# A graph network of two layers: the layer's weight moves from the rows that are gathered to the rows that are summed

**Profile.** One profiled execution on the slowest core, in us unless ns is written; L12 is line 12 of the kernel. 1 busy time (PEld: TensorE's weight loads), 2 busy tenths in 40 slices (PEclk: granted clock), 3 DMA queues, 4 the chain that ended last, 5 costly groups with the idle time before them and its releaser, 6 DMA issues.

```text
span 2845.9 us, 38972 instructions
## 1 busy us (share of the span) xinstructions
PE 2422.7 (85%) x7439; PEld 1055.5 (37%) x7439; DVE 2277.2 (80%) x4586; ACT 556.6 (20%) x1926; POOL 1928.0 (68%) x2014
## 2 busy tenths in 40 slices
PE   5899999958998899998998887888888888888886
PEld 2377777723333333333333332222222222222222
DVE  7799999947788788888878876777777777877776
ACT  2366666611111111111111111000000000000000
POOL 1035655667777777777777765777777777777775
PEclk9899999979999999999999998999999999999999
DMA  4211111047777888887777775777777777777776
GB/s 127 86 51 43 43 42 35 25 119 238 239 243 242 243 248 243 242 242 241 242 243 242 246 233 175 232 230 229 229 229 229 234 232 231 230 229 229 229 231 188
DMA packets 201168, 553.80 MB, mean 195 GB/s; under 512 B 41583, under 2 KB 44612, under 8 KB 201122
## 3 DMA queue, kind: packets, MB, share of 16 engines
q0 software_dynamic: 146272, 457.16, 54.5%
q1 hardware_dynamic: 40810, 70.49, 7.7%
q10 hardware_dynamic: 14040, 25.61, 2.4%
HBM read 499.04 MB, written 54.07 MB: 194 GB/s over the span
## 4 chain that ended last, share of the span: by engine, by line
PE 36%; issue 23%; DVE 16%; POOL 13%; DMA 8%; DVEq 2%; ACT 1%; POOLq 0%; ACTq 0%; SPq 0%
PE bank L814 27%; POOL row_ring L592 12%; DMA row_ring<-support,staged_index 7%; PE bank L652 6%; DVE work L1105 3%; DVE acc L1113 2%; PE bank L770 2%; DVE acc L914 2%; POOL sorted_units L570 1%; DVE stats L884 1%; DVE work L1061 1%; DVE row_ring L1026 1%; DVE work L1055 1%; DVEq L1117 1%; DVE place L1030 1%
## 5 line engine op out<-in xcount | busy, mean ns | idle before, releaser
L592 POOL DMA_INDIRECT row_ring<-support,staged_index x1740 | 1665.8, 957 | 563.7 <-issue 496.4
L814 PE MATMUL bank<-row_ring,work 128*128 128x512 f32 x3480 | 1752.2, 619 | 313.2 <-DVE work L1105 152.5
L1113 DVE TENSOR_TENSOR acc<-bank,acc 128x512 f32 x1740 | 1202.7, 691 | 451.9 <-PE bank L814 398.8
L814 PEld LDWEIGHTS bank<-row_ring,work 128*128 128x128 f32 x3480 | 581.4, 190 | 1423.7 <-DVE work L1105 754.1
L1105 DVE TENSOR_SCALAR work<-iota,local_row,weight 128x128 f32<-128x128 f32 x1752 | 646.1, 370 | 1.2 <-issue 1.1
L1369 ACT COPY staged_index<-row_index 128x3 int32 (+1 forms) x584 | 111.8, 192 | 1731.4 <-PE bank L814 1725.2
L652 PE MATMUL bank<-wt,hidt 128*128 128x512 f32 (+1 forms) x784 | 392.0, 615 | 1.1 <-ACT hidt L1218 0.9
L570 POOL DMA_INDIRECT sorted_units<-unit_out,dest_now x221 | 232.9, 1054 | 193.4 <-ACT dest_now L1321 130.7
L1331 ACT ACTIVATE work<-work,row_ring 125x52 f32<-125x52 f32 x850 | 203.7, 324 | 97.9 <-DVE work L1055 97.8
L652 PEld LDWEIGHTS bank<-wt,hidt 128*128 128x128 f32 (+1 forms) x784 | 151.3, 199 | 175.2 <-issue 173.4
L770 PE MATMUL bank<-work 125*128 125x104 f32 x1700 | 205.9, 276 | 5.2 <-ACT work L1331 3.7
(11 more groups left out here) (119 smaller groups left out, 664.4 us busy)
## 6 DMA issues: line engine op xcount, KB each, us to landing
row_ring<-support,staged_index POOLq DMA_INDIRECT x1740, 3.8
xin<-in_x SPq DMA_DIRECT2D x96, 256.0 KB, 2.8
support<-sup ACTq DMA_DIRECT2D x96, 256.0 KB, 3.5
x<-xin SPq DMA_DIRECT2D x48, 256.0 KB, 3.7
xin<-x SPq DMA_DIRECT2D x48, 256.0 KB, 4.2
out<-xin SPq DMA_DIRECT2D x48, 256.0 KB, 3.9
sorted_units<-unit_out,dest_now POOLq DMA_INDIRECT x221
sorted_units<-zeros SPq DMA_DIRECT2D x3, 612.5 KB, 10.7
```

The source lines that it names most:

```text
L592: g.indirect_dma_start(rows[j][:], None, support[ly.n], bass.IndirectOffsetOnAxis(ap=staged_index[:, j:j + 1], axis=0))\
L814: mm(bank[4 + j % 4][:], sel[:, j, :], rows[j][:], start=True, stop=True).then_inc(ly.summed, 1)
L1113: v.tensor_tensor(at, bank[4 + j % 4][:], at, ALU.add).then_inc(ly.added, 1)
```

**Timings so far.**

| what | value |
|---|---|
| median time of three runs | 2847.52 us |
| the profiled execution's span | 2845.9 us |
| TensorE (PE) busy | 2422.7 us, 85% |
| TensorE weight loads (PEld) | 1055.5 us, 37% |
| VectorE (DVE) busy | 2277.2 us, 80% |
| ScalarE (ACT) busy | 556.6 us, 20% |
| GpSimd (POOL) busy | 1928.0 us, 68% |
| matmuls with the layers' weights (L652) | 784, 392.0 us busy |
| transposes of the normed tiles (L643) | 392, 63.6 us busy |
| gathers (L592) | 1740, mean 957 ns |

**Computes.**

```python
# x: 6250 x 512 f32; src, dst: 106250 edges; two 512 x 512 weights
h = jnp.maximum(_layernorm(x), 0.0)
x = x + segment_sum(h[dst] * edge_weight[:, None], src) @ w0.T
h = jnp.maximum(_layernorm(x), 0.0)
x = x + relu(segment_sum((h @ w1)[dst] * edge_weight[:, None], src))
```

**Patch.** The layers gather `hidden`, the normed and rectified rows, in place of `support`. A tile's product with the weight is made after its rows are summed: ScalarE copies the tile's sum out of `acc` (and zeroes it in layer 0), TensorE transposes it, ScalarE copies the transposed tile, TensorE multiplies it with the layer's weight, and VectorE reads the product from PSUM where it read `acc` before. So the sort has no transposes and products beside it, layer 0 keeps one product for each tile, and layer 1 gets one. The last three tiles of a layer are normed or finished after its last chunk.

```diff
-        support = [nc.dram_tensor(f"support{n}", [NODES, D], F32).ap() for n in range(2)]
+        hidden_dram = [nc.dram_tensor(f"hidden{n}", [NODES, D], F32).ap() for n in range(2)]
...
-PART_AT = (3, 7, 11, 15)
+TURN_AT = 17
+PART_AT = (5, 7, 9, 11)
+SUM_AT = 14
+SCALE_AT = 17
...
+            def store_hidden(d, t, j2, n):
+                wait_alone(sp, d.hid_ready, t + 1)
+                sp.dma_start(tile_rows(hidden_dram[d.n], t, n), hid[j2][0:n, :]).then_inc(d.hid_stored[j2], 16)
...
     # TensorE: the sort
-                    for i in range(BT):
-                        if SLOT_GROUP[i] == gr and not last:
-                            slot(b * BT + (EARLY + i), i)
...
     # TensorE: a layer
+                                if now and i == TURN_AT:
+                                    turn_tile(ly, t, 1 - k)
                                 chunk(ly, it * BODY + at, at % U, it * (BODY // U) + at // U)
-                                if dense_too and i in PART_AT:
-                                    product_part(d, t, k, P, PART_AT.index(i))
+                                if past and i in PART_AT:
+                                    product_part(ly, t - 1, k, PART_AT.index(i))
...
+                    turn_tile(ly, TILES - 2, 1)
+                    product(ly, TILES - 2, 1)
+                    turn_tile(ly, TILES - 1, 0)
+                    product(ly, TILES - 1, 0)
+                layer_spread(layer[0])
+                layer_spread(layer[1])
...
     # VectorE: layer 0's norm, layer 1's end
-                    v.tensor_tensor(xin[j][0:n, :], xin[j][0:n, :], tile_acc(t, n), ALU.add)\
+                    dve.wait_ge(layer[0].product, t + 1)
+                    v.tensor_tensor(xin[j][0:n, :], xin[j][0:n, :], bank[2 + j][0:n, :], ALU.add)\
                         .then_inc(d.x1_ready, 1)
...
+                dve.wait_ge(layer[1].product, t + 1)
+                v.scalar_tensor_tensor(out=xin[j][0:n, :], in0=bank[2 + j][0:n, :], scalar=0.0, in1=xin[j][0:n, :],
                                        op0=ALU.max, op1=ALU.add).then_inc(fin_ready, 1)
...
+                    for t in range(TILES - 3, TILES):
+                        use(t, t % 2, t // 2)
+                        use_more(t, t % 2)
...
     # ScalarE
+            def take(ly, t, j, count):
+                if not isinstance(t, int) or t >= 2:
+                    act.wait_ge(ly.turned, t - 1)
+                wait_alone(act, ly.added, count)
+                a.copy(agg[j][:], tile_acc(t, P)).then_inc(ly.taken, 1)
+                if ly is layer[0]:
+                    wait_alone(act, ly.taken, t + 1)
+                    a.copy(tile_acc(t, P).rearrange("p (z w) -> p z w", z=KB), bcast(zeros[:, 0:P], 1, KB))\
+                        .then_inc(acc_zeroed, 1)
+
+            def copy_turned(ly, t, j):
+                act.wait_ge(ly.turned, t + 1)
+                if not isinstance(t, int) or t >= 2:
+                    act.wait_ge(ly.product, t - 1)
+                a.copy(hidt[j][:], bank[j][:]).then_inc(ly.hidt_ready, 1)
...
+                    copy_turned(ly, TILES - 3, 0)
+                    if normed:
+                        hidden(norm[1], TILES - 4, 1, 1, P)
+                    take(ly, TILES - 2, 1, SPREAD_CHUNKS - H)
+                    copy_turned(ly, TILES - 2, 1)
+                    take(ly, TILES - 1, 0, SPREAD_CHUNKS)
+                    copy_turned(ly, TILES - 1, 0)
+                    if normed:
+                        for t in range(TILES - 3, TILES):
+                            norm_tile(t)
```

More of the change, by code:

```diff
@@ L169, in build_gnn @@
         hidt = [sb(f"hidt{j}", [P, D], F32) for j in range(2)]
-        sup = [sb(f"sup{j}", [P, D], F32) for j in range(2)]
+        agg = [sb(f"agg{j}", [P, D], F32) for j in range(2)]
         stats = sb("stats", [P, 4, 6], F32)
@@ L288, in __init__ @@
                 self.x1_ready = sem(f"x1_ready{n}")
-                self.x1_stored = [sem(f"x1_stored{n}{j}") for j in range(4)]
+                self.x1_stored = [sem(f"x1_stored{n}{j}") for j in range(2)]
                 self.stats_done = sem(f"stats_done{n}")
@@ L295, in __init__ @@
                 self.hid_ready = sem(f"hid_ready{n}")
[L296 to L300, removed]
+                self.hid_stored = [sem(f"hid_stored{n}{j}") for j in range(2)]
         class Layer:
@@ L311, in __init__ @@
                 self.added = sem(f"added{n}")
-        dense = [Dense(0), Dense(1)]
+                self.taken = sem(f"taken{n}")
+                self.turned = sem(f"turned{n}")
+                self.hidt_ready = sem(f"hidt_ready{n}")
+                self.product = sem(f"product{n}")
+                self.used = norm[1].x1_ready if n == 0 else fin_ready
+        norm = [Norm(0), Norm(1)]
+        fin_ready = sem("fin_ready")
         layer = [Layer(0), Layer(1)]
         acc_zeroed = sem("acc_zeroed")
-        fin_loaded = [sem(f"fin_loaded{j}") for j in range(4)]
-        fin_ready = sem("fin_ready")
-        fin_stored = [sem(f"fin_stored{j}") for j in range(4)]
+        fin_loaded = [sem(f"fin_loaded{j}") for j in range(2)]
+        fin_stored = [sem(f"fin_stored{j}") for j in range(2)]
         FILLS = 14
@@ L380, in _, with load, step @@
             sp.dma_start(wt[1][:], w1.rearrange("(q p) o -> p q o", p=P)).then_inc(weights_loaded, 16)
[L381 to L396, removed]
+            def load(t, j, n):
+                sp.dma_start(xin[j][0:n, :], tile_rows(x, t, n)).then_inc(norm[0].x_loaded[j], 16)
+            def store_hidden(d, t, j2, n):
+                wait_alone(sp, d.hid_ready, t + 1)
+                sp.dma_start(tile_rows(hidden_dram[d.n], t, n), hid[j2][0:n, :]).then_inc(d.hid_stored[j2], 16)
+            def step(t, j):
+                store_hidden(norm[0], t, j % 2, rows_of(t))
+                if not isinstance(t, int) or t + 4 < TILES:
+                    load(t + 4, j, rows_of(t + 4))
             for t in range(4):
@@ L403, in _ @@
                 sp.dma_start(flat[q].rearrange("p (z w) -> p z w", z=ZR), zeros_wide).then_inc(table_zeroed, 16)
-            for t in range(4, COUNTING + 5):
-                load(t, t % 4, P)
+            for t in range(COUNTING + 1):
+                step(t, t % 4)
             sp.wait_ge(group_count_ready, 1)
@@ L415, in _ @@
                 .then_inc(col_count_in, 16)
-            for t in range(COUNTING + 5, EARLY + 2):
-                load(t, t % 4, P)
+            for t in range(COUNTING + 1, EARLY - 2):
+                step(t, t % 4)
             sp.wait_ge(dest_steps, 6)
@@ L424, in _ @@
             sp.dma_start(chunk_tile[:], chunk_tile_dram).then_inc(chunk_tile_in, 16)
-            with sp.Fori(EARLY // 4, TILES // 4 - 1) as it:
+            with sp.Fori(EARLY // 4 - 1, TILES // 4 - 2) as it:
                 for j in range(4):
[L428 to L431, removed]
+                    step(it * 4 + (j + 2), (j + 2) % 4)
+            for t in range(TILES - 7, TILES):
+                step(t, t % 4)
             sp.wait_ge(scattered[0], 16 * UCOLS * -(-BLOCKS // 2))
@@ L441, in _, with finish_tiles @@
                 sp.wait_ge(table_ready[half], 3)
[L443 to L457, removed]
+            def finish_tiles(in_turn):
+                d = norm[1]
                 def load_x(t, j, uses):
                     if not isinstance(uses, int) or uses:
-                        wait_alone(sp, d.hid_ready, t - 1)
                         wait_alone(sp, d.x1_stored[j], uses * 16)
@@ L485, in store_out, with tiles_in_turn @@
                     sp.dma_start(tile_rows(out, t, rows_of(t)), xin[j][0:rows_of(t), :]).then_inc(fin_stored[j], 16)
-                tiles_in_turn(load_x1, store_out)
+                in_turn(load_x1, store_out)
                 for j in range(2):
[L488 to L524, removed]
+                    sp.wait_ge(fin_stored[j], 16 * (TILES // 2 + 1 - j))
+            def tiles_in_turn(load, store):
+                load(0, 0, 0)
+                load(1, 1, 0)
+                with sp.Fori(0, TILES // 2 - 1) as it:
+                    for j in range(2):
+                        store(it * 2 + j, j)
+                        load(it * 2 + (j + 2), j, it + 1)
+                store(TILES - 3, 0)
+                load(TILES - 1, 0, TILES // 2)
+                store(TILES - 2, 1)
+                store(TILES - 1, 0)
+            finish_tiles(tiles_in_turn)
         @block.gpsimd
@@ L591, in gather @@
                 def gather(j):
-                    g.indirect_dma_start(rows[j][:], None, support[ly.n],
+                    g.indirect_dma_start(rows[j][:], None, hidden_dram[ly.n],
                                          bass.IndirectOffsetOnAxis(ap=staged_index[:, j:j + 1], axis=0))\
@@ L596, in gather_loop @@
                 for j in range(2):
-                    pool.wait_ge(dense[ly.n].sup_stored[j], 16 * ((TILES - j + 1) // 2))
+                    pool.wait_ge(norm[ly.n].hid_stored[j], 16 * ((TILES - j + 1) // 2))
```

(193 more changed lines are left out.)

110 lines of the change are left out of this document (22 added, 88 removed).

**Forecast.** The prediction took VectorE to bound the sort once TensorE was relieved, and the gather to bound both layers. It summed 2847.5 - 22 (sort) + 16 (ends) to about 2841 us and predicted 2840 us, 2827 to 2857 in 8 of 10 cases.

**Effect.** Run time stayed within half a per cent, down by 0.19%.

| | before | after |
|---|---|---|
| median | 2844.32 us (2841.21 to 2849.73, 16 runs) | 2838.73 us (2834.74 to 2843.81, 16 runs) |
| ratio, 95% interval | | 0.9981, 0.9974 to 0.9989 |
| span of the profiled execution | 2845.9 us | 2842.1 us |

The change makes the kernel 0.19% faster, 5.6 us by the medians. The profiled execution after took 2843.81 us, 5 us above its median, so its span shows 3.8 us of the gain.

What follows compares the result with a forecast made beforehand.

Steps and rivals of the forecast that it cites:

- three terms: Sort 22 us shorter, layers at the same pace, and the two ends 16 us longer together.
- VectorE then sets the pace, and only its idle time can be won: Sort: without layer 0's matmuls and transposes on TensorE, VectorE's unchanged work is the limit; its idle is 6 us in 100.
- I estimate 22 us won of some 29 that VectorE idles: Whole sort, with the products ahead of the first ranks: 22 us won of some 29 idle from 140 to 560 us.
- The layers should keep their pace: Both layers: the gather sets the pace, 1.26 and 1.27 us per chunk, and layer 1's new product is hidden.
- An estimate of 6 us more: Between the layers: add, norm and relu of the last tile, which waits for its x, replace a copy and store.
- about 10 us: Kernel's end: two transposed tiles, sixteen matmuls (6.9 us) and their copies come between the last sum and the final add.
- The case for slower: Sort wins only 8 us, TensorE's clock drops in the tails, which cost 22 us: 2861 us; chance of slower 0.20.

**Why the prediction was right in its total and wrong in two of its three terms.**

The main cause of the gain is one that the prediction did not have: VectorE's instructions that use a tile's sum (the add of x in layer 0, the relu and add that finish a tile in layer 1) read PSUM instead of a second SBUF tile and no longer delay GpSimd's gathers, which set the layers' pace. In the kernel before, that operand alone, changed in layer 1 (the output then leaves out layer 1's sums), shortened the layer's gathers from 1099.0 to 1088.1 us and the kernel from 2845.06 to 2831.54 us. In the kernel before, these instructions lengthened gathers by 5.3 us in all in layer 0 and 10.7 us in layer 1; after the change they lengthened none. The two layers win 16 us from first gather to last add: 12.7 us of it lies in the gathers and 3.6 us behind the last one, for which no run shows a cause. The sort wins 6 us, and two longer tails take 19 us back. The forecast was 2840 us and the measured median is 2838.73, but that is luck: errors of 16 us in the sort and 16 us in the layers cancelled, and the sum stood on 2847.5 us, the median of three runs, where 16 runs give 2844.32.

- "VectorE then sets the pace, and only its idle time can be won" was right: VectorE's idle time from 140 to 560 us fell by 6.1 us and the sort by 6.2. "I estimate 22 us won of some 29 that VectorE idles" failed. Of the 29.0 us only 14.8 were waits for TensorE; 3.3 were for an earlier step of VectorE's own and 10.9 lay in gaps under 0.15 us, and both stayed as they were. And the estimate took TensorE as fast as before once it had less to do. Without the products TensorE was granted 0.50 from 75 to 140 us and 0.83 from 300 to 400 us, against 0.95 before in the latter stretch; 27 of 83 groups of the permutation's matmuls took over 3.5 us, against none of 81, and VectorE still waited 8.8 us. With matmuls that nothing reads put in the products' place, the clock was 0.93, the wait 4.3 us, and the sort 13.6 us shorter than before. So of those 13.6 us the changed kernel gives about 7 back to the lower clock; sorts that no edit touches differ by up to 3.

- "The layers should keep their pace" failed: from first gather to last add layer 0 won 5.3 us and layer 1 11.0. That the gather sets both was right, and that layer 1's new product is hidden too: TensorE's busy time from 2200 to 2800 us rose from 495 to 543 us, and the layer got faster. What was missed is that gathers could become shorter. The row that said so was there: layer 1, with less work on TensorE, VectorE and ScalarE, made a gather every 1.27 us where layer 0 made one every 1.26, and the prediction took the two as equal. In layer 1 42 of 47 such instructions lengthened a gather, in layer 0 15 of 47; after, none. The change also moved the instruction by three chunks, and that alone would have won much of it in layer 1: with SBUF read again in the changed kernel (the output then leaves out the products), 9 of 46 in layer 1 lengthened a gather, by 2.6 us in all against 10.7 before, and 13 of 46 in layer 0, by 4.5 us against 5.3. That kernel took 2847.99 us, against 2845.06 before.

- "An estimate of 6 us more" between the layers and "about 10 us" at the end were nearly the right size: 9.3 and 9.4 us were measured. Between the layers the mechanism was right too: the last tile "waits for its x behind the third last", as forecast, and that load was under-sized, as it took 7.0 us. With a buffer of its own for that x, 4.9 us of the tail went. At the end the forecast named matmuls and copies; the chain led through the same load, of 7.1 us, but taking it away saved only 0.9 us, since the products that it hid end at nearly the same time.

- The case for slower had VectorE winning only 8 us in the sort and the tails costing 22 us: 6 and 19 were measured, and had the layers kept their pace, the kernel would by these numbers have been some 12 us slower (an estimate). Its reason for the tails did not hold: TensorE was granted 1.00 while it made the last two products of each layer (1700 to 1708.5 us and 2824.9 to 2833.5 us).

**What to carry to other kernels.**

Where GpSimd's gathers set the pace, look at their longest and not only their median duration, and at what VectorE does when a long one starts: reading one operand from PSUM, or moving the instruction inside the gather's period, can be worth more than the work removed elsewhere: here the layers won 16 us and the sort 6. Taking work off TensorE was worth only what VectorE truly waited for, less what a lower granted clock cost the work that stayed. Moving a product behind a sum lengthened the end of both layers, and there a load into a reused buffer is the first thing to look for.

**What the runs showed of the hardware that was not expected.**

- A VectorE instruction of 0.69 us with two f32 SBUF inputs lengthened a gather's span on GpSimd from 0.95 us to as much as 1.47 us, but only if it was under way when the gather started, and then by what was left of it less 0.12 to 0.13 us (104 gathers in three kernels; seven that began within 25 ns of the instruction kept their length). The same instruction at the same place with one input in PSUM lengthened none (42 of 47 against 0 of 47).
- Twenty matmuls of 125x104 f32 took 2.46 us at a granted clock of 1.00 and 4.41 us at 0.54.
- Matmuls whose result nobody reads made the kernel faster: 2832.45 us with them against 2838.73 without, or 0.9951 and 0.9981 of the kernel before.
